# First attention: the keys' norm scaling on ScalarE in thirteen per-block copies, instead of one VectorE operation

**Profiler page.** How to read it: one execution, slowest core, us unless ns; L and a number is a source line. 1 busy time by engine, 2 the same in 40 slices (tenths; PEclk the granted TensorE clock), 3 DMA queues, 4 the chain that set the end, 5 groups by cost and what they waited for, 6 DMA issues and landing times. The chain is left out here.

```text
span 4112.3 us, 81674 instructions
## 1 busy us (share of the span) xinstructions
PE 3592.8 (87%) x24716; PEld 3299.7 (80%) x24716; DVE 3069.7 (75%) x5555; ACT 2693.3 (65%) x5427; POOL 1790.2 (44%) x1239
## 2 busy tenths in 40 slices
PE   5999999999999999999857799999998999974994
PEld 4888888888888888898846687878877878864994
DVE  5787777878778787787749588778887888873553
ACT  4766667667676666677622387777876878753773
POOL 2676666665666666667610311102112011005665
PEclk9999999999999999999978899999999999986997
DMA  5656557566565565655520100000000000024663
GB/s 136 170 134 153 155 137 186 128 160 153 138 174 133 152 167 126 180 140 138 137 64 20 59 1 26 2 25 26 1 26 18 9 26 1 4 84 175 225 226 122
DMA packets 247954, 425.36 MB, mean 103 GB/s; under 512 B 53168, under 2 KB 220080, under 8 KB 241968
## 3 DMA queue, kind: packets, MB, share of 16 engines
q1 hardware_dynamic: 203456, 356.81, 30.9%
q10 hardware_dynamic: 40960, 54.56, 5.1%
q0 software_dynamic: 3072, 8.39, 0.6%
HBM read 176.86 MB, written 39.32 MB: 53 GB/s over the span
## 5 line engine op out<-in xcount | busy, mean ns | idle before, releaser
L411 POOL TENSOR_TENSOR a_pt_lo<-a_pt_lo,a_pt_hi 128x768 fp32r<-128x768 f32 (+1 forms) x512 | 1051.1, 2087 | 668.2 <-ACT a_pt_hi L585 668.2
L1469 DVE TENSOR_TENSOR a_pt_lo<-a_ps_t,a_pt_hi 128x384 fp32r<-128x384 f32 (+1 forms) x1024 | 571.8, 586 | 182.1 <-ACT a_pt_hi L1410 180.9
L1410 ACT CAST a_pt_hi<-a_ps_t 128x384 fp32r<-128x384 f32 (+1 forms) x1024 | 470.2, 515 | 162.4 <-PE a_ps_t L1332 160.6
L695 DVE CUSTOM_DVE_ANT_0 a_prob<-a_ps_s,a_mask 128x832 f32<-128x832 f32 x512 | 503.8, 1011 | 76.3 <-DMA a_pt_lo<-a_prob 36.3
L590 ACT ACTIVATE a_prob<-a_prob,a_negmax 128x1664 f32<-128x1664 f32 x256 | 432.0, 1688 | 172.4 <-DVE a_negmax L702 160.4
L424 PE MATMUL a_ps_o<-a_pt_hi,a_v_hi 128*128 128x256 f32 x1664 | 487.3, 293 | 44.7 <-POOL a_pt_lo L411 44.5
L1332 PE MATMUL a_ps_t<-a_ident,a_prob 128*128 128x128 f32 x3328 | 498.4, 285 | 26.5 <-DVE a_pt_lo L1469 15.5
L1487 DVE CUSTOM_DVE_ANT_0 a_prob<-a_ps_s,a_mask 128x804 f32<-128x804 f32 x512 | 486.8, 988 | 43.4 <-PE a_ps_s L1325 20.3
L684 DVE STREAM_TRANSPOSE a_prob<-a_prob 128x1664 f32<-128x1664 f32 x256 | 485.7, 1897 | 21.1 <-issue 20.8
L1332 PEld LDWEIGHTS a_ps_t<-a_ident,a_prob 128*128 128x128 f32 x3328 | 374.8, 144 | 128.9 <-DVE a_pt_lo L1469 91.2
L425 PE MATMUL a_ps_o<-a_pt_hi,a_v_lo 128*128 128x256 f32 x1664 | 473.8, 285 | 0.0
(11 more groups left out here) (278 smaller groups left out, 8740.1 us busy)
## 6 DMA issues: line engine op xcount, KB each, us to landing
a_pt_lo<-a_prob SPq DMA_DIRECT2D x1536, 104.0 KB, 3.0
a_pt_lo<-a_prob ACTq DMA_DIRECT2D x512, 104.0 KB, 3.2
f_w_raw<-in_w SPq DMA_DIRECT2D x23, 1536.0 KB, 6.5
f_w_raw<-in_w SPq DMA_DIRECT2D x23, 768.0 KB, 8.2
a_wq_g<-in_wq SPq DMA_DIRECT2D x32, 512.0 KB, 3.9
a_wo_g<-in_wo SPq DMA_DIRECT2D x32, 512.0 KB, 3.6
ctx_own<-in_ctxT SPq DMA_DIRECT2D x8, 1664.0 KB, 7.1
a_ctx_lo<-ctx_own SPq DMA_DIRECT2D x8, 1664.0 KB, 8.5
```

Of the source, the lines that this page charges most:

```text
L411: nc.gpsimd.tensor_tensor(lo, f(lo), f(hi), ALU.subtract).then_inc(pt_low, 1)
L695: nc.vector.tensor_tensor_reduce(prob[head % SIDES][:, q, k].rearrange("p (c k) -> p c k", c=2), ps_s[:, 2 * c:2 * c + 2, 0:CW0], maskt[:, ...
L1410: nc.scalar.copy(pt_hi[head % 2][:, k0:k0 + w, q * P:(q + 1) * P], ps[:, 0:w * P].rearrange("p (k s) -> p k s", k=w)).then_inc(high_ok, 1)
L1469: nc.vector.tensor_tensor(pt_lo[head % 2][:, k0:k0 + w, q * P:(q + 1) * P], ps_t[:, bank, 0:w * P].rearrange("p (k s) -> p k s", k=w), f(p ...
```

**Old kernel.**

| what | value |
|---|---|
| time, median of 3 (range) | 4109.04 us (4106.01 to 4112.78) |
| profiled execution: its own time, its span | 4114.43 us, 4112.3 us |
| busy share of the span: PE, DVE, ACT, POOL | 87%, 75%, 65%, 44% |
| us 200 to 1800, within the first attention: PE, DVE, ACT, POOL busy | 1479.45, 1277.01, 1101.69, 1049.55 of 1600 us |
| the `kn` operation (L643) | 32 in the kernel, 1880 ns shortest, 3525 median, 4032 longest |

**Reference program.**

```python
q = (hidden_states @ Wq + bq).reshape(b, s, NH, HD).transpose(0, 2, 1, 3)
k = (encoder_hidden_states @ Wk + bk).reshape(b, se, NKV, HD).transpose(0, 2, 1, 3)
v = (encoder_hidden_states @ Wv + bv).reshape(b, se, NKV, HD).transpose(0, 2, 1, 3)
q = _rmsnorm(q, qn_w)
k = _rmsnorm(k, kn_w)          # k * rsqrt(mean(k*k) + eps) * kn_w, for each key
scores = jnp.einsum('bhsd,bhed->bhse', q, k) * scale
scores = scores + attention_mask[:, None, :, :]
probs = jax.nn.softmax(scores.astype(jnp.float32), axis=-1).astype(q.dtype)
out = jnp.einsum('bhse,bhed->bhsd', probs, v)
```

**Patch.** One VectorE multiply of all 13 key blocks becomes 13 ScalarE activations (Identity with a scale for each partition), in the four groups of blocks that the transposes use (4, 3, 3 and 3 blocks). The first two groups (7 copies) stand at the beginning of slot at+3, behind the high part of the values (`vh`) and ahead of ScalarE's share of the block moves and its two exponentials; the last two (6 copies) stand at the end of the slot, behind both exponentials. Each transpose group waits for its own group of copies and no longer for all 13 blocks.

```diff
@@ first_plan
-        put("dve", "mid", at + 3, "kn", to)
+        for i in range(4):
+            put("act", *(("begin", at + 3) if i < 2 else ("last", at + 3)), "kn", to, i)
@@ block.tensor
                     elif kind == "kt":
-                        pe.wait_ge(k_norm, nb * G0 + n + 1)
+                        pe.wait_ge(k_norm, (nb * G0 + n) * 4 + j + 1)
@@ block.scalar
+                    elif kind == "kn":
+                        act.wait_ge(k_rstd, nb * G0 + n + 1)
+                        for k in KGROUPS[j]:
+                            keys = kv_raw[:, k, 0:HD0]
+                            norm = nc.scalar.activation(keys, keys, ACT.Identity, bias=0.0, scale=krstd[:, k:k + 1])
+                        norm.then_inc(k_norm, 1)
@@ block.vector
-                    elif kind == "kn":
-                        dve.wait_ge(k_rstd, nb * G0 + n + 1)
-                        k3 = kv_raw[:, :, 0:HD0]
-                        nc.vector.tensor_tensor(k3, k3, krstd[:, :].unsqueeze(2).to_broadcast([P, KT, HD0]),
-                                                ALU.mult).then_inc(k_norm, 1)
```

**Outcome.** The edit saved 0.73% of the run time.

The changed kernel takes 4078.36 us (4072.47 to 4082.45) beside 4107.52 us for the kernel before in the same series. The ratio is 0.9927, with a 95% interval of 0.991 to 0.9944: about 0.7% faster, 29 us of the median.

The account below looks back on a forecast made before the run. The prediction took TensorE to bound the first attention. Savings of 4.7 us a batch, 38 us over 8 batches, less 5 us for the ScalarE copies, left 33 us: 4076 us forecast, range 4050 to 4106 us.

Parts of the forecast that it names:

- The step on GpSimd: First attention: two of a batch's four groups wait for GpSimd's low parts; removing the multiply saves 1.3 us in each.
- The step on the output sum: First attention: one group of a batch waits 2.88 us for the output sum behind VectorE's backlog; 1.8 us saved.
- The small term for the fourth group: First attention: the fourth group of a batch has almost no wait for the output sum; 0.3 us saved.
- The cost on ScalarE: Thirteen copies add 3.9 us of ScalarE a group, seven delaying the next exponential by 2.1 us; 5 us off the gain.
- The strongest way to a slower kernel: Seven copies ahead of ScalarE's block moves and exponentials delay turns and transposes, 1 us a group beyond savings: about 4141 us.

**Why the prediction was right in its sum, and where two of its terms were not.**

**The main cause.** VectorE's multiply of the keys (two operands in SBUF) ran at the same time as GpSimd's subtraction, which forms the low fp32r parts of the probabilities for TensorE's product with the values, and the two engines held each other up. GpSimd's four operations took 9.86 us beside the multiply and 8.25 us without it, and TensorE waited for them 24.6 us in a stretch of 1600 us before the change and 6.8 us after it. The sharpest test put a filler in the multiply's place that keeps VectorE busy as long (3.35 us) and doesn't disturb GpSimd: the kernel took 4087.0 us beside 4110.3 for the one before. With a filler of half the length it took 4079.8, with nothing in its place 4075.8, with the change 4078.9. Of the 34 us that lie between the kernel before and the one without any scaling, about 23 are GpSimd's delay by these medians, 7 the multiply's stretched length, and 4 its own work. Only the first is clear of noise (the interval of the long filler is 20 to 33 us below the kernel before). The ends of the first attention in the traces give 34, 3 and 5 us for the three. The filler freed VectorE a little as well, 18 us of busy time out of 1606, but TensorE's waits for VectorE's output sum fell by only 1.1 us with it, and those for GpSimd by 25.5.

The Trainium skill states the mechanism under "SBUF — State Buffer", section "Terms": VectorE and GpSimd share a pair of ports, which one of them holds for a full instruction while the other stops altogether. The traces agree: with the multiply cut into thirteen tensor_scalar operations, one of them took 0.27 us by itself and 1.88 us beside GpSimd's subtraction, about as long as one whole operation of GpSimd (1.83 us).

**The step on GpSimd held, and was a little too small.** It said that TensorE waits for GpSimd in two of a batch's four groups and would save 1.3 us in each, 20.8 us over 8 batches. In the batch around us 610 to 860 the wait for the low parts fell from 1.87 to 0.47 us in one group and from 2.11 to 0.47 in another, and over the first 2000 us from 33.6 to 9.2 us in total, by 24.4. It took most of GpSimd's stretch of 2.06 us (9.86 against 7.80 us) as removable: 1.61 us of it went (8.25 us), and the rest belongs to the low part of the weights, which VectorE still forms there.

**The step on the output sum was mis-sized.** It said that TensorE waits for VectorE's output sum behind the multiply's backlog, and gave one group of a batch 1.8 us, 14.4 us in all, from one wait of 2.88 us. That was one of two outliers in the stretch of 1600 us (2.88 and 3.68 us); nearly all other waits of the kind before the change were 0.84 to 1.21 us, and those after it are 0.92 to 0.93 us. The total over 2000 us fell from 23.5 to 17.1 us, by 6.4. The row of totals, 20.8 us in 19 waits, with a mean of 1.1 us, would have said so.

**The small term for the fourth group was nothing where it was looked at.** It gave that group 0.3 us, 2.4 us in all. In one batch, from the first score matmul behind the loop's turn to the first projection, TensorE took 13.0 us before (851.66 to 864.67) and 13.0 us after (838.79 to 851.79).

**The cost on ScalarE held about.** The copies were to cost little, 5 us in all, as ScalarE has idle time to give and the last six end about when they are needed. Seven copies took 2.16 us (2.1 were expected) and six 1.85. TensorE's waits for the scaled keys went from 3.3 us, once, to 10.7 us in 14 waits, 7.4 us more. Leaving the scaling out altogether gained 3 us on the changed kernel in the medians and 5 to 8 us in the traces. So what the output sum gave (6.4 us) the keys took back, and the fall of TensorE's idle time, 24.4 us, is as large as the fall of its waits for GpSimd. The Trainium skill, "ScalarE: Activation LUTs", section "What ACT_TABLE_LOAD costs", gives 186 ns, 0.833 ns a number and 93 ns for a pointer operand, and 93 ns of overlap between neighbours. By these figures such a copy of 128 numbers is estimated at 386 ns; the trace has 388 in the median.

**One term was not in the sum at all: TensorE's busy time, in large part its clock.** The same 12288 matmuls of the first attention kept TensorE busy 1882.1 us before and 1871.7 after. The granted clock was at its lower level of 1.2 GHz for 119.5 us of this stretch before and 105.8 us after, and TensorE was busy for 105.4 and 90.7 us of that. A matmul of the scores follows the one before it in 0.35 us at the lower level and in 0.19 us at the upper one, so these 14.7 us less at the lower level are worth about 7 of the 10.3 us, an estimate; the other 3 stay open. The kernels that waited more were also busy longer: with 135 to 142 us of idle time TensorE was busy 1870 to 1875 us (five traces), with 161 and 165 us 1881 and 1882, and with the 226 us of the thirteen tensor_scalar operations 1917, of whose stretch 228.7 us were at the lower level. What makes the clock fall was not tested.

**How the sum came out is in part luck.** It had 38 us of gain, 5 of cost and so 33 us; 29 and 31 were measured in two series, and 35.8 us lie between the two traces. In the traces the output sum brought 8 us less than its term, the fourth group 2 us less, and the waits for the copies cost 2 us more. Against that, GpSimd's term brought 4 us more and the busy time, which had no term, 10. These errors cancel by chance.

**The strongest way to a slower kernel was a real one.** It was that the delay of ScalarE's exponentials passes on to VectorE's turns of 32x32 blocks and to the transposes. With all thirteen copies at the slot's beginning the turn waited 3.85 us for the exponential and the kernel took 4108.6 us, no faster than before. TensorE's waits for the output sum were then 38.8 us instead of 17.1. With six behind the exponentials the turn waits 2.09 us, and this is hidden in the group shown, because VectorE next waits for TensorE in any case (another 0.57 us).

**What to carry to other kernels.**

In this kernel an operation of VectorE with two operands in SBUF that stood beside GpSimd's subtraction had two prices, its own stretched time (3.54 us instead of 1.88) and GpSimd's (9.86 us instead of 8.25). Compare the other engine's time for the same work with and without it; where the bottleneck waits for GpSimd, moving that operation to ScalarE can pay more than its busy time suggests. Do not cut it into many small ones without a trace, as each may wait for a turn of its own: thirteen of them made this kernel 98 us slower. When work moves to an engine with spare time, put what is needed last behind what others wait for: the same thirteen copies gained 0.7% in two places and nothing when they all stood ahead of the exponentials. And size a wait by its row of totals and counts, not by one wait in a timeline.

**What the runs showed of the hardware.**

- A tensor_scalar on VectorE with one tensor of 128 numbers a partition and a scale for each partition takes 0.27 us by itself, and 1.88 us beside GpSimd's tensor_tensor, although it has one SBUF tensor. I had expected it to collide little: thirteen of them were put at 2.5 to 3.5 us and took 7.41 us in the group shown, which is also the median of the 32 groups (2.67 to 9.61 us). Beside GpSimd's two short operations on 8 numbers a partition it kept its 0.27 us. The Trainium skill, "GPSIMD Engine Reference", section "1. Specifications", names as contending those VectorE instructions that have two SBUF inputs or run in a 2-port mode. Which mode these ran in no run here shows.
- bn_stats of 256 numbers showed no collision: ten of them took 3.35 us beside GpSimd's low parts, which took 8.24 us (8.24 and 8.25 in the changed kernel, where nothing stands in that place). The turn of 1664 numbers shows none either: 1.89 to 1.92 us in all 256 of the kernel before.
- An undisturbed filler of 1.7 us in each of 32 groups cost 4 us over the kernel without any scaling, and one of 3.35 us cost 11 (in the medians of two series). The multiply, with about the same VectorE time (3.5 us) spent in a collision, cost 23 us more than the long filler: a busy share doesn't show what an operation costs its neighbour.
